# A recurrent layer with attention and experts: where the low parts, the top-8 chain, the first V and the last output run

## The chip, the cores and the metric

One core of a Trainium2 chip runs the kernel: TensorE (PE), VectorE (DVE), ScalarE (ACT), GpSimd (POOL) and SyncE (SP, which here only issues DMAs). Each takes its instructions in program order and waits on semaphores. The metric is the device time of one execution in microseconds; the profile covers one execution.

## The reference

Tokens: 8 batches of 512 rows of 128. All is float32.

```python
xn = layernorm(x)
# attention: 16 heads of 64, windows of 128 rows, causal, plus 32 chosen rows of each batch
h = xn * rsqrt(mean(xn * xn) + EPS) * norm_w
q, k, v = h @ w_q, h @ w_k, h @ w_v
idx = top_k(h @ scorer_w + scorer_b, 32)            # rows of the batch that all may see
attn = softmax(concat([local scores of the window, scores against k[idx]]))
s = xn + (attn @ [v of the window, v[idx]]) @ w_out
# ffn: a shared expert of width 1024, and 8 routed ones of width 512, top 2, 640 slots each
shared = silu(xn @ sg) * (xn @ su) @ sd
routed = scatter_add(w * (silu(xg @ rg[e]) * (xg @ ru[e])) @ rd[e])
g = silu(shared + routed)
out = x + s * g
```

## The kernel before

The program has three stages, each a block of its own: no engine begins a stage before all have ended the one before it. B = 8 batches, W = 4 windows of P = 128 rows, G = 4 groups of HG = 4 heads, E = 8 experts. A float32 product that must be exact enough is made of three (`product`, lines 182 to 184): every operand is split into a high part (a copy rounded to the matmul's format) and a low part (the rest, by a subtraction).

**Stage 1** (`stage1`) does layernorm, routing and the shared expert. DVE normalises batch by batch: `ln_a` (statistics, L425 to L431), `ln_b` (the root's refinement, L415 to L443, after a first guess by a power on POOL, `root_guess` and `norm_guesses`), `ln_d` (the rows, L458). PE turns the rows (L705), ACT copies them (L634, high part L635), DVE makes their low part (`turned_low`, L466). PE first computes the logits (L728), then for each of 8 column blocks j of the shared weights gate and up products, and one block later the down product (L697); ACT takes silu (L656), DVE multiplies (`silu_up`, L530). The shared weights wsg and wsu come in two halves; ACT makes their high parts (L626) and POOL their low parts (`low_parts`, L350), the first pair between its first two powers. POOL later scatters the rows to the experts' slots in DRAM.

**Stage 2** (`stage2`) runs the experts. Expert e has 8 sub-steps s of six products (gate, then up) of 128x320; after sub-step 1 PE does the down products of the expert before (40 instructions, L1109) and turns the next one's rows (L1090). ACT takes silu (L896), DVE multiplies (L1006). Experts 0, 1, 6 and 7 are written out, 2 to 5 run in a loop on PE, ACT and DVE. Beside the sub-steps runs a chain that finds each batch's 32 highest scores and gathers their rows: `turn_scores` (PE, expert 0), `take_scores`, `keep_scores` (DVE), four times `greatest` and `strike` (experts 2 to 5, sub-steps 4 and 6), `chosen` (expert 6, sub-step 1), `counted` (a running sum, L957, sub-step 3), `turn_chosen` (PE, sub-step 5, small transposes L1043 and L1047), `as_columns`, one-hot rows, `pick_rows` (PE, expert 7), `take_rows`, `turn_rows`, `take_columns` (hgT), and four `global_keys` (L1076), whose results ACT saves. Two tables `beside` say where each link stands. `global_mask` follows at DVE's end.

**Stage 3** (`stage3`) is the attention, 32 groups one after another. PSUM's eight banks: sx and sy (banks 0, 2 and 1, 3) take the scores of even and odd windows, xb (4, 5) q and the transposes, ob (6, 7) k, V, the values and the output. For group i PE runs: `scores(0)` (two windows), the last transposes, local values (L1313) and, after `scores(1)`, global values (L1323) of group i-1, the projections q and k of group i+1, `turn` 0 (transposes of the quotients of windows 0 and 1, L1351), V of group i+1, `turn` 1. DVE adds the mask and finds the maximum (`mask_scores`, L1450), inverts the sums (L1459), saves q, k, V (L1468 to L1474); ACT takes the exponentials (L1579) and saves transposes and values (L1589, L1585); POOL divides (L1658) and, per batch, gathers the experts' rows (L1667) and weights them (L1713). The stage begins with 64 value products of the chosen rows (`all_global_values`, L1415) in banks 0 to 3, which four ACT copies (L1618) must empty before the first scores, then all six projections of group 0; DVE computes the routing weights (`weights`, L1548 to L1552) before its first mask. After the last group's scores there is no next group: PE does `turn` 0, 24 output products of groups 0 to 2 (`last_output`, L1379, banks 2 and 3), `turn` 1, `turn` 2, values, and the last 8 output products; DVE then finishes each half of the rows with three operations (`finish_half`, L1506 to L1514) and SP stores it.

## Time and profile before

| | us |
|---|---|
| median of three runs | 738.04 (737.62 to 740.91) |
| the profiled execution | 739.25 |
| its span, first to last instruction | 737.3 |
| PE busy | 705.5 (96%) |
| DVE, ACT, POOL busy | 493.4, 421.1, 447.6 |

Stage 1 lasts to 180.6 us, stage 2 to 294.0. "Idle before" in brackets says how long the engine stood still ahead of a row and what ended it. "Granted clock" is TensorE's: 1.00 is 2.4 GHz, 0.50 is 1.2 GHz. PE busy means only that a product was in flight, at whatever clock.

### The profile page before, as it was taken

The page shows a single profiled execution, that of the slowest core. Times are in us where ns is not written, and L with a number is a line of the kernel's source. Part 1 is how long each engine was busy: PE and PEld are TensorE (multiplying, and loading weights), DVE is VectorE, ACT ScalarE, POOL GpSimd, SP SyncE. Part 2 cuts the span into 40 slices and gives each one's busy share as a digit, 9 for nine tenths or more (in the row PEclk, how much of TensorE's full clock was granted, in tenths as well). Part 3 has the DMA queues.
Part 4 walks back from the last instruction along what each step waited for, and adds up shares of the span by engine and source line. Part 5 has one row for each costly group of instructions (what it writes and reads, how often), then busy time and mean ns, then how long its engine had stood idle before and what let it go on. Part 6 is the DMA issues. An engine that isn't in the chain of part 4 may idle for free.

```text
span 737.3 us, 21519 instructions
## 1 busy us (share of the span) xinstructions
PE 705.5 (96%) x7746; PEld 597.3 (81%) x7746; DVE 493.4 (67%) x2083; ACT 421.1 (57%) x1460; POOL 447.6 (61%) x606
## 2 busy tenths in 40 slices
PE   3999999999999998899999999999999999999996
PEld 2888898888999987677877877877887878878865
DVE  5986677654444443678588588588588588686772
ACT  3233333224434323578588598588589588587691
POOL 6685555645423340288768577587587597587571
PEclk9999999999999999999999999999999999999998
DMA  8940000002143410100001001001001010010010
GB/s 193 295 127 26 26 26 26 30 31 82 58 129 105 131 33 24 29 20 13 12 13 38 13 14 38 12 13 38 13 14 37 13 28 24 13 34 16 17 44 15
DMA packets 44612, 34.37 MB, mean 47 GB/s; under 512 B 4704, under 2 KB 39520, under 8 KB 44512
## 3 DMA queue, kind: packets, MB, share of 16 engines
q1 hardware_dynamic: 39552, 23.48, 11.5%
q0 software_dynamic: 4096, 8.40, 4.0%
q8 instruction: 61, 1.00, 0.6%
q10 hardware_dynamic: 864, 1.18, 0.6%
q14 instruction: 39, 0.32, 0.1%
HBM read 20.98 MB, written 12.06 MB: 45 GB/s over the span
## 4 chain that ended last, share of the span: by engine, by line
PE 55%; DVE 2%; ACT 1%; issue 1%; POOL 0%; DVEq 0%
PE bank L1313 8%; PE bank L182 7%; PE bank L1351 7%; PE bank L1364 7%; PE bank L183 6%; PE bank L184 6%; PE bank L1295 4%; PE bank L1323 4%; PE bank L1289 4%; PE bank L1379 1%; ACT ex L1579 1%; DVE late L1487 1%; PE bank L1415 0%; DVE qT L1468 0%; DVE sm L1450 0%
## 5 line engine op out<-in xcount | busy, mean ns | idle before, releaser
L1579 ACT ACTIVATE ex<-sm,nmx 128x160 f32<-128x160 f32 x512 | 211.7, 425 | 7.6 <-DVE nmx L1450 7.4
L1658 POOL TENSOR_TENSOR prob<-ex,rec 128x512 f32<-128x512 f32 x128 | 133.0, 1039 | 97.9 <-DVE rec L1459 97.9
L1450 DVE CUSTOM_DVE_ANT_0 sm<-bank,maskb 128x160 f32<-128x160 f32 x512 | 133.4, 321 | 29.5 <-PE bank L1295 13.1
L1589 ACT ACTIVATE pT<-bank 128x512 f32<-128x512 f32 (+1 forms) x160 | 74.7, 508 | 101.9 <-PE bank L1351 101.8
L1579 ACT ACTIVATION_READ_ACCUMULATOR ex<-sm,nmx 128x1 f32 x512 | 101.4, 198 | 0.0
L656 ACT ACTIVATE sil<-bank 128x512 f32<-128x512 f32 x64 | 38.3, 598 | 103.4 <-PE bank L184 102.8
L340 POOL DMA_INDIRECT xg_dram<-xn_all,dest_all x64 | 64.7, 1011 | 29.9 <-issue 17.6
L1667 POOL DMA_INDIRECT g_st<-eo_dram,gd x64 | 62.6, 979 | 20.9 <-issue 13.0
L697 PEld LDWEIGHTS bank<-wsd,acts 128*128 128x128 f32 x512 | 67.1, 192 | 6.4 <-DVE acts L530 1.5
L530 DVE TENSOR_TENSOR acts<-sil,bank 128x512 f32<-128x512 f32 x64 | 43.9, 687 | 41.9 <-PE bank L184 34.3
L1006 DVE TENSOR_TENSOR acte<-sile,bank 128x320 f32<-128x320 f32 x64 | 30.8, 482 | 57.1 <-ACT sile L896 57.0
L697 PE MATMUL bank<-wsd,acts 128*128 128x128 f32 x512 | 68.0, 276 | 0.4 <-DVE acts L530 0.4
L1313 PE MATMUL bank<-pT,vv 128*64 128x128 f32 x1024 | 63.5, 276 | 0.0
L1351 PEld LDWEIGHTS bank<-ident,prob 64*128 64x128 f32 x1024 | 39.7, 138 | 26.3 <-issue 22.0
L1313 PEld LDWEIGHTS bank<-pT,vv 128*64 128x64 f32 x1024 | 55.5, 136 | 2.4
L1295 PE MATMUL bank<-kT,qT 64*64 64x160 f32 x1024 | 56.9, 296 | 0.0
L1351 PE MATMUL bank<-ident,prob 64*128 64x64 f32 x1024 | 52.7, 232 | 2.8 <-POOL probg L1658 1.7
L1658 POOL TENSOR_TENSOR probg<-ex,rec 128x128 f32<-128x128 f32 x128 | 55.0, 430 | 0.0
L1364 PE MATMUL bank<-wo,oT 128*128 128x128 f32 x448 | 51.7, 276 | 0.2 <-DVE kT L1470 0.2
L1364 PEld LDWEIGHTS bank<-wo,oT 128*128 128x128 f32 x448 | 50.5, 192 | 0.7 <-issue 0.3
L896 ACT ACTIVATE sile<-bank 128x320 f32<-128x320 f32 x64 | 28.2, 440 | 39.8 <-PE bank L184 36.3
L1289 PE MATMUL bank<-kT,qT 64*64 64x96 f32 x1024 | 47.5, 255 | 3.1 <-DVE nmx L1450 3.1
(231 smaller groups left out, 1736.1 us busy)
## 6 DMA issues: line engine op xcount, KB each, us to landing
xg_dram<-zeros SPq DMA_DIRECT2D x1, 2560.0 KB, 10.8
xgr<-xg_dram SPq DMA_DIRECT2D x8, 320.0 KB, 3.6
eo_dram<-late SPq DMA_DIRECT2D x8, 320.0 KB, 2.8
...
xg_dram<-xn_all,dest_all POOLq DMA_INDIRECT x64
```

The source lines that it names most:

```text
L340: pool.indirect_dma_start(out=xg_dram, out_offset=bass.IndirectOffsetOnAxis(ap=dest_all[:, c, k, w:w + 1], axis=0), in_=xn_all[:, c, w, :] ...
L697: t = pe.matmul(down[:, w * D:(w + 1) * D], acts[:, j % 2, w * P:(w + 1) * P], wsd[:, j, :], start=(j == 0 and w == 0), stop=(j == SB - 1) ...
L1289: pe.matmul(banks[w % 2][m0:m0 + HP, blk * KEYS + k0:blk * KEYS + k0 + HP + NG], qT[par][r0:r0 + 64, blk, w * P + m0:w * P + m0 + HP], kT[ ...
L1295: t = pe.matmul(banks[w % 2][m0:m0 + HP, blk * KEYS:(blk + 1) * KEYS], qT[par][r0:r0 + 64, blk, w * P + m0:w * P + m0 + HP], kT[par][r0:r0 ...
L1313: pe.matmul(ob[p][r0:r0 + HD, w * P:(w + 1) * P], vv[par][:, w, HOME[c] * HD:(HOME[c] + 1) * HD], pT[:, w, c, :], start=(w == 0), stop=Fal ...
L1351: t = pe.transpose(turn_banks[k][h][:, (n * HG + c) * HP:(n * HG + c + 1) * HP], src, ident[rows, rows])
L1364: t = pe.matmul(ob[0][:, w * D:(w + 1) * D], oT[:, g, f, w * P:(w + 1) * P], wo[:, g, f, :], start=(g + f == 0), stop=(g == G - 1 and f == 1))
L1450: t = dve.tensor_tensor_reduce(out=sm[w % 2][:, c0 + c, :], in0=o[:, c * KEYS:(c + 1) * KEYS], in1=maskb[:, w, :], scale=-1.0, scalar=BIG, ...
L1579: t = act.activation(ex[w % 2][:, c, :], sm[w % 2][:, c, :], ACT.Exp, bias=nmx[w % 2][:, c:c + 1], scale=-1.0, accum_out=ssum[w % 2][:, c: ...
L1589: act.activation(turned_to(k, h), turned_from(k, h), ACT.Copy).then_inc(turn_evac[k][h], 1)
L1658: t = pool.tensor_tensor(dst[:, w, :, :], ex[w % 2][:, :, k0:k1], rec[w % 2][:].unsqueeze(2).to_broadcast([P, HG, k1 - k0]), ALU.mult)
L1667: pool.indirect_dma_start(out=g_st[:, k, w, :], out_offset=None, in_=eo_dram, in_offset=bass.IndirectOffsetOnAxis(ap=gd[:, k, w:w + 1], ax ...
```

## The change

1. The low parts of the shared weights are computed on DVE (`shared_low`), the first pair ahead of `turned_low` of the first batch, the second pair after the next statistics.
2. The loops of stage 2 on PE, ACT and DVE are written out. `greatest` and `strike` run beside experts 1 to 4, and the links behind them are spread over experts 5 to 7, mostly one or two sub-steps further apart; the masks run beside expert 7. `all_global_values` runs at the end of stage 2.
3. In stage 3 V of group 0 is computed behind the first scores and saved behind the first two masks; `weights` moves into group 1.
4. In the last group the output products of groups 0 to 2 stand ahead of and behind `turn` 0, six pairs each, in banks 0 and 1; all its transposes go through xb. Local values are split in two around `turn` 2. DVE takes half of the copies from ACT, and prepares silu, its product with xn and the sum with x so that two operations per half are left. POOL weights the last gathered rows after the second quotients and not after the fourth.

```diff
...
-                def low_parts(f):
-                    cols = slice(f * HF, (f + 1) * HF)
-                    for k, (w2, w_sb) in enumerate(((wsg2, wsg), (wsu2, wsu))):
-                        pool.wait_ge(ws_high, 2 * f + k + 1)
-                        pool.tensor_tensor(w2[:, 1, cols], w_sb[:, cols], w2[:, 0, cols], ALU.subtract)\
-                            .then_inc(ws_low, 1)
                 root_guess(0)
-                low_parts(0)
...
-                low_parts(1)
...
+                def shared_low(f):
+                    cols = slice(f * HF, (f + 1) * HF)
+                    for k, (w2, w_sb) in enumerate(((wsg2, wsg), (wsu2, wsu))):
+                        dve.wait_ge(ws_high, 2 * f + k + 1)
+                        dve.tensor_tensor(w2[:, 1, cols], w_sb[:, cols], w2[:, 0, cols], ALU.subtract)\
+                            .then_inc(ws_low, 1)
...
+                shared_low(0)
                 turned_low(0, 0)
                 ln_a(1, 1)
+                shared_low(1)
...
-                            if last and i == 1 and s == 7:
-                                save_keys(0)
-                                save_keys(1)
-                body(0, first=True)
-                with act.Fori(1, E // 2 - 1) as r:
-                    body(r)
-                body(E // 2 - 1, last=True)
+                            if last and i == 1 and s in (6, 7):
+                                save_keys(s - 6)
+                for r in range(E // 2):
+                    body(r, first=r == 0, last=r == E // 2 - 1)
...
-                def greatest(r, i):
-                    n = r * 2 + i - 2
+                def greatest(n):
...
-                    settle(dve)
-                    dve.max(top[:], wk8[i][:]).then_inc(top_ready, 1)
...
+                    dve.max(top[:], wk8[n % 2][:]).then_inc(top_ready, 1)
...
-                beside = {(0, 0, 5): [take_scores], (0, 0, 6): [keep_scores],
-                          (E // 2 - 1, 0, 1): [chosen], (E // 2 - 1, 0, 3): [counted],
-                          (E // 2 - 1, 0, 5): [as_columns, lambda: one_hot(0)],
-                          (E // 2 - 1, 0, 6): [lambda: one_hot(1)],
-                          (E // 2 - 1, 0, 7): [lambda: one_hot_scaled(0)], (E // 2 - 1, 1, 0): [lambda: one_hot_scaled(1)],
-                          (E // 2 - 1, 1, 3): [take_rows], (E // 2 - 1, 1, 5): [take_columns]}
+                beside = {(0, 5): [take_scores], (0, 6): [keep_scores], (5, 1): [chosen], (5, 3): [counted],
+                          (5, 7): [as_columns], (6, 0): [lambda: one_hot(0)], (6, 1): [lambda: one_hot(1)],
+                          (6, 4): [lambda: one_hot_scaled(0)], (6, 5): [lambda: one_hot_scaled(1)],
+                          (7, 1): [take_rows], (7, 3): [take_columns], (7, 5): [lambda: global_mask(0)],
+                          (7, 6): [lambda: global_mask(1)]}
+                for n in range(NG // 8):
+                    beside[1 + n, 4] = [lambda n=n: greatest(n)]
+                    beside[1 + n, 6] = [lambda n=n: strike(n)]
...
-                with dve.Fori(1, E // 2 - 1) as r:
-                    body(r)
...
-                for f in range(2):
-                    global_mask(f)
...
+                for r in range(E // 2):
+                    body(r, last=r == E // 2 - 1)
...
-                beside = {(0, 0, 4): turn_scores, (E // 2 - 1, 0, 5): turn_chosen,
-                          (E // 2 - 1, 1, 2): pick_rows, (E // 2 - 1, 1, 4): turn_rows,
-                          (E // 2 - 1, 1, 6): lambda: global_keys(0), (E // 2 - 1, 1, 7): lambda: global_keys(1)}
+                def all_global_values():
+                    pe.wait_ge(eact_ready, E * STEPS)
...
+                beside = {(0, 4): turn_scores, (5, 6): turn_chosen, (7, 0): pick_rows, (7, 2): turn_rows,
+                          (7, 5): lambda: global_keys(0), (7, 6): lambda: global_keys(1)}
...
+                all_global_values()
...
-            last_bank = (sx[1], sy[1])
+            last_bank = (sx[0], sy[0])
...
+            def banks_of(i, k):
+                return xb if i == B * G - 1 else turn_banks[k]
...
+                            if i == 1:
+                                pe.wait_ge(a_evac, USES)
...
+                    if i == B * G - 1:
+                        wait_turned(pe, (k - 1) % len(RUNS), i if k == 0 else i + 1)
...
+                def last_output(h, gs):
...
-                        pe.wait_ge(sx_read, B * G * W)
-                        pe.wait_ge(sy_read, B * G * W)
-                    for h in range(2):
-                        for w in range(2 * h, 2 * h + 2):
-                            for g in gs:
-                                for f in range(2):
-                                    pe.wait_ge(o_evac, ((B - 1) * G + g) * 2 + f + 1)
...
+                        pe.wait_ge((sx_read, sy_read)[h], B * G * W - 1)
+                    for w in range(2 * h, 2 * h + 2):
+                        for g in gs:
+                            for f in range(2):
+                                pe.wait_ge(o_evac, ((B - 1) * G + g) * 2 + 2)
...
+                    if first and g == 0:
+                        project(0, 0, (4, 5))
...
+                    if not after_it:
+                        last_output(0, range(G - 1))
                     turn(b, g, 0)
-                    if last and g == G - 1:
-                        last_output(range(G - 1))
+                    if not after_it:
+                        last_output(1, range(G - 1))
...
-                def all_global_values():
...
-                all_global_values()
-                project(0, 0, range(USES))
+                project(0, 0, range(4))
...
+                values_local(B - 1, G - 1, (0, 1))
                 turn(B - 1, G - 1, 2)
-                values_local(B - 1, G - 1)
+                values_local(B - 1, G - 1, (2, 3))
                 values_global(B - 1, G - 1)
-                last_output((G - 1,))
+                for h in range(2):
+                    last_output(h, (G - 1,))
...
+                ll = Chain(dve, lastc, 4)
+                def prepare_silu(b):
+                    ll.round(0)
+                    dve.wait_ge(ef_ready, b + 1)
+                    ll.link(dve.scalar_tensor_tensor(ff, ef[:], 1.0, ff, ALU.add, ALU.mult))
+                    ll.link(dve.tensor_scalar(ff, ff, 0.5, None, ALU.mult))
+                def prepare_sum(b):
+                    ll.link(dve.tensor_tensor(ss, ff, xn_all[:, b, :, :], ALU.mult))
+                    dve.wait_ge(xf_loaded, B * PIECES * DMA)
+                    ll.link(dve.tensor_tensor(x_fin[:], ss, x_fin[:], ALU.add))
...
                     dve.wait_ge(out_done, n + 1)
                     v = slice(2 * h, 2 * h + 2)
                     dve.tensor_tensor(ss[:, v, :], last_bank[h][:, 0:2 * D].rearrange("p (w d) -> p w d", w=2),
-                                      xn_all[:, b, v, :], ALU.add).then_inc(out_read, 1)
-                    dve.wait_ge(out_read, n + 1)
-                    dve.wait_ge(silu_ready, B)
-                    dve.scalar_tensor_tensor(ss[:, v, :], ss[:, v, :], 0.5, ff[:, v, :], ALU.mult, ALU.mult)\
-                        .then_inc(prod_ready, 1)
+                                      ff[:, v, :], ALU.mult).then_inc(prod_ready, 1)
                     dve.wait_ge(prod_ready, n + 1)
...
+                    if first and g == 0:
+                        take(0, 0, (4, 5))
+                    if first and g == 1:
+                        weights()
...
-                    turned_high(b, g)
+                    if after_it:
...
+                    if not after_it:
+                        turned_high(b, g, 0)
...
-                take(0, 0, range(USES))
-                weights()
+                take(0, 0, range(4))
...
-                for part in ("ff", "ff+", "silu"):
+                for part in ("ff", "ff+"):
                     finish(B - 1, part)
+                turned_high(B - 1, G - 1, 1)
+                prepare_silu(B - 1)
+                turned_high(B - 1, G - 1, 2)
+                prepare_sum(B - 1)
+                dve.wait_ge(pv_done, B * G * 2)
+                dve.tensor_copy(oT[:, G - 1, 1, :], ob[1][:]).then_inc(o_evac, 1)
...
-                    for h in range(2):
+                    for h in range(1 if last and g == G - 1 else 2):
...
-                for h in range(2):
-                    save_turned(B - 1, G - 1, 2, h)
-                for f in range(2):
-                    save_values(B - 1, G - 1, f)
+                tanh_part(B - 1)
+                save_turned(B - 1, G - 1, 2, 0)
+                save_values(B - 1, G - 1, 0)
...
+                def weigh(b):
+                    pool.wait_ge(gathered, (b + 1) * (2 * W * DMA))
...
+                        if w == 1 and last and g == G - 1:
+                            weigh(b)
...
```

DVE at the start of stage 1, first before and then after the change. wsg and wsu are the shared weights (one row per low part), xnT is turned_low, BN_STATS begins the second batch's statistics.

```order
L441 TENSOR_TENSOR t<-t,mv 128x4
L442 TENSOR_SCALAR var<-t 128x4
L443 TENSOR_SCALAR var<-t 128x4
L458 TENSOR_SCALAR xn_all<-xn_all,mv,rstd 128x128 x4
L610 TENSOR_TENSOR rs<-rs,normw 128x1
L466 TENSOR_TENSOR xnT<-xnT 128x512
L425 BN_STATS st<-xn_all 128x6 x4
L429 BN_AGGR mv<-st 128x2 x4
L431 TENSOR_SCALAR var<-mv 128x4
```

```order
L434 TENSOR_SCALAR var<-t 128x4
L449 TENSOR_SCALAR xn_all<-xn_all,mv,rstd 128x128 x4
L609 TENSOR_TENSOR rs<-rs,normw 128x1
L529 TENSOR_TENSOR wsg<-wsg 128x512
L529 TENSOR_TENSOR wsu<-wsu 128x512
L457 TENSOR_TENSOR xnT<-xnT 128x512
L416 BN_STATS st<-xn_all 128x6 x4
L420 BN_AGGR mv<-st 128x2 x4
L422 TENSOR_SCALAR var<-mv 128x4
L529 TENSOR_TENSOR wsg<-wsg 128x512
L529 TENSOR_TENSOR wsu<-wsu 128x512
```

Four low parts now stand on DVE, two ahead of turned_low and two behind the statistics.

PE where stage 2 ends (the branches) and stage 3 begins, before and after. wde is the last down product, wv with hgT the value products of the chosen rows, wq the first projection, kT with qT the scores, wv with hTs the V projection.

```order
L184 MATMUL bank<-xgT,wue 128x320
L1076 MATMUL bank<-hgT,wk 128x256 x6
L1109 MATMUL bank<-wde,acte 128x128 x20
L1730 UNCONDITIONAL_BRANCH
L1242 UNCONDITIONAL_BRANCH
L1415 MATMUL bank<-wv,hgT 32x256 x32
...
L184 MATMUL bank<-wv,hTs 128x256
L1289 MATMUL bank<-kT,qT 64x96 x4
L1295 MATMUL bank<-kT,qT 64x160 x4
```

```order
L1064 MATMUL bank<-hgT,wk 128x256 x4
L1109 MATMUL bank<-wde,acte 128x128 x20
L1075 MATMUL bank<-wv,hgT 32x256 x32
L1755 UNCONDITIONAL_BRANCH
L1245 UNCONDITIONAL_BRANCH
L183 MATMUL bank<-hTs,wq 128x512
...
L185 MATMUL bank<-hTs,wk 128x512
L1294 MATMUL bank<-kT,qT 64x96 x4
L1300 MATMUL bank<-kT,qT 64x160 x4
L183 MATMUL bank<-wv,hTs 128x256
```

The value products moved ahead of the change of stage, and V of group 0 behind the first scores.

PE in the last group, from its last-but-one global values to the end, before and after. prob and probg are the quotients that are turned, wo with oT the output products, vv and vgbd local and global values.

```order
L1323 MATMUL bank<-pT,vgbd 128x512 x2
L1351 MATMUL bank<-ident,prob 128x64 x16
L1379 MATMUL bank<-wo,oT 128x128 x24
L1351 MATMUL bank<-ident,prob 128x64 x16
L1351 MATMUL bank<-ident,probg 128x64 x8
L1313 MATMUL bank<-pT,vv 64x128 x16
L1323 MATMUL bank<-pT,vgbd 128x512 x2
L1379 MATMUL bank<-wo,oT 128x128 x8
```

```order
L1329 MATMUL bank<-pT,vgbd 128x512 x2
L1383 MATMUL bank<-wo,oT 128x128 x12
L1356 MATMUL bank<-ident,prob 128x64 x16
L1383 MATMUL bank<-wo,oT 128x128 x12
L1356 MATMUL bank<-ident,prob 128x64 x8
L1319 MATMUL bank<-pT,vv 64x128 x8
L1356 MATMUL bank<-ident,prob 128x64 x8
L1356 MATMUL bank<-ident,probg 128x64 x8
L1319 MATMUL bank<-pT,vv 64x128 x8
L1329 MATMUL bank<-pT,vgbd 128x512 x2
L1383 MATMUL bank<-wo,oT 128x128 x8
```

The 24 output products stand around the first transposes instead of behind them, and half of the local values ahead of the last transposes.

DVE behind the last group's masks, before and after. pT is a copy of transposes, late holds the routed sum and then silu, oT a copy of values.

```order
L1440 COPY pT<-bank 128x8x64
L1459 RECIPROCAL rec<-ssum 128x4
L1481 TENSOR_TENSOR late<-g_st 128x512
L1484 TENSOR_TENSOR late<-late,ffn_all 128x512
L1491 SCALAR_TENSOR_TENSOR late<-ef,late 128x512
L1506 TENSOR_TENSOR late<-bank,xn_all 128x256
L1510 SCALAR_TENSOR_TENSOR late<-late 128x256
L1514 TENSOR_TENSOR o_fin<-late,x_fin 128x256
```

```order
L1458 RECIPROCAL rec<-ssum 128x4 x2
L1439 COPY pT<-bank 128x8x64
L1480 TENSOR_TENSOR late<-g_st 128x512
L1483 TENSOR_TENSOR late<-late,ffn_all 128x512
L1439 COPY pT<-bank 128x4x64
L1506 SCALAR_TENSOR_TENSOR late<-ef,late 128x512
L1507 TENSOR_SCALAR late<-late 128x512
L1439 COPY pT<-bank 128x8x64
L1511 TENSOR_TENSOR late<-late,xn_all 128x512
L1513 TENSOR_TENSOR x_fin<-late,x_fin 128x512
L1587 COPY oT<-bank 128x512
L1521 TENSOR_TENSOR late<-bank,late 128x256
L1524 TENSOR_TENSOR o_fin<-late,x_fin 128x256
```

Two more copies of transposes and one of values stand on DVE, and each half ends in two operations in place of three.

## Rows read from the trace of the kernel before

**Rows 1.** The page: busy us, share of the span, instructions.

```profile
PE 705.5 (96%) x7746; PEld 597.3 (81%) x7746; DVE 493.4 (67%) x2083; ACT 421.1 (57%) x1460; POOL 447.6 (61%) x606
```

**Rows 2.** TensorE's waits: line, whom for, us in total, times, longest.

```profile
PE bank L1289 <- DVE nmx L1450: 3.1, 1, 3.1
PE bank L1351 <- POOL probg L1658: 1.7, 2, 1.2
...
PE bank L1043 <- DVE sel L957: 1.3, 1, 1.3
...
PE bank L1076 <- DVE hgT L982: 0.6, 1, 0.6
```

**Rows 3.** Timeline, start: start us, length us, engine, line, operation, tiles.

```profile
6.89 1.25 POOL L350 TENSOR_TENSOR wsg<-wsg 128x512 fp32r<-128x512 f32 x1
6.93 1.24 DVE L415 TENSOR_TENSOR t<-yv 128x4 f32<-128x4 f32 x1 [1.17 <-POOL yv L313]
...
9.93 0.63 ACT L626 ACTIVATE wsu<-wsu 128x512 fp32r<-128x512 f32 x1 [0.96 <-DMA wsu<-in_L_ffn_su]
...
11.39 0.15 DVE L610 TENSOR_TENSOR rs<-rs,normw 128x1 f32<-128x1 f32 x1
...
13.48 1.85 PE L728 MATMUL bank<-rs,xnT 128*128 128x9 f32 x8 [0.78 <-ACT xnT L634]
...
13.86 1.44 DVE L466 TENSOR_TENSOR xnT<-xnT 128x512 fp32r<-128x512 f32 x1 [2.32 <-ACT xnT L635]
```

**Rows 4.** Two lines of DVE in the whole span: shortest, median, longest ns.

```profile
L415 DVE TENSOR_TENSOR t<-yv x16: 153/158/1236, 6.9 to 137.9; 128x4 f32<-128x4 f32 x8, 128x8 f32<-128x8 f32 x8
...
L466 DVE TENSOR_TENSOR xnT<-xnT x8: 678/684/1440, 13.9 to 150.2; 128x512 fp32r<-128x512 f32 x8
```

**Rows 5.** Timeline, end of the loop's first round, and the running sum.

```profile
227.14 0.31 PE L183 MATMUL bank<-xgT,wue 128*128 128x320 f32 x1
227.29 0.31 PE L184 MATMUL bank<-xgT,wue 128*128 128x320 f32 x1
227.59 0.41 PE L182 MATMUL bank<-xgT,wge 128*128 128x320 f32 x1
...
262.23 1.76 DVE L957 TENSOR_TENSOR_SCAN sel<-onesr,sel 8x512 f32<-8x512 f32 x1
```

**Rows 6.** Timeline, end of stage 2 and first group.

```profile
293.64 0.38 SPq L819 DMA_DIRECT2D eo_dram<-late  x1
...
294.43 1.28 ACT L1615 ACT_TABLE_LOAD   x1 [0.81 <-PEq L1730]
...
294.46 3.66 PE L1415 MATMUL bank<-wv,hgT 128*32 128x256 f32 x64 [1.65 <-PEq L1730]
...
302.20 1.40 DVE L1474 COPY vv<-bank 128x512 f32<-128x512 f32 x2 [0.39 <-PE bank L184]
...
304.82 0.32 DVE L1450 CUSTOM_DVE_ANT_0 sm<-bank,maskb 128x160 f32<-128x160 f32 x1 [0.19 <-DVE wts L1552]
```

**Rows 7.** Stretch: length, PE, PEld, DVE, ACT, POOL busy, granted clock, DMA, GB/s.

```profile
717.60:721.00 3.40, 3.40 (x18) 3.40 (x18) 0.38 (x2) 1.54 (x7) 3.15 (x5) 0.51 0.11 29
```

**Rows 8.** Timeline, last group.

```profile
712.89 1.13 PE L1323 MATMUL bank<-pT,vgbd 64*128 64x512 f32 x4
...
714.30 1.06 ACT L1585 ACTIVATE oT<-bank 128x512 f32<-128x512 f32 x2
...
716.62 7.25 PE L1379 MATMUL bank<-wo,oT 128*128 128x128 f32 x48
...
720.31 1.89 POOL L1713 TENSOR_TENSOR g_st<-g_st,wts 128x1024 f32<-128x1024 f32 x1
...
725.06 0.46 PE L1351 MATMUL bank<-ident,prob 64*128 64x64 f32 x8 [0.79 <-ACT pT L1589]
...
732.24 3.33 SPq L1238 DMA_DIRECT2D out<-o_fin  x6
```

**Rows 9.** Chain of what ended last: 32 output products of another batch.

```profile
358.96 7.36 PE bank L1364 x64
```

121 lines of the change are left out of this document (55 added, 66 removed).

## The prediction

> **What bounds the kernel now.** I read first the busy shares: TensorE works 705.5 of 737.3 us [rows 1], so time can only be won where it stands still or runs at the lower clock. Then TensorE's waits, longest first [rows 2], to see after whom it stands; then the timeline of the stretches where those waits lie: the start [rows 3], the expert stage [rows 5], its end with the first attention group [rows 6], and the last group [rows 8]. The table of stretches [rows 7] shows TensorE at a granted clock of 0.51 (1.2 GHz) for 3.4 us in the last group; it was so in two more places, for 3.3 us after the wait for sel and for 3.2 us after the wait of 3.1 us. Elsewhere PE runs nearly without a gap, so what an edit wins in these places should arrive at the end as it is.
>
> **Part 1, low parts of the shared weights.** While POOL subtracts the first two low parts (1.25 us each, from 6.89), two operations of DVE on 4 numbers a partition take 1.24 us and, the next one, 1.19 [rows 3]; the usual length is 0.158 [rows 4]. They are in the chain that normalises the first rows. With POOL out of the way they take 0.16 each, and all behind them comes 2.1 us earlier: the rows, the transposes, ACT's copies. ACT's fourth high part ends at 10.56 [rows 3] and the first copy of the turned rows would want to start at 10.65, so ACT just keeps up. PE's first shared product stands behind the logits, which end at 13.48 + 1.85 = 15.33 [rows 3] and now at 13.25. DVE does two low parts (0.69 each, the usual length of such an operation [rows 4]) between the rows and turned_low, from 9.45 to 10.85, where it would otherwise wait for ACT until 11.8. turned_low took 1.44 us beside POOL's third low part [rows 3]; it takes 0.69 and ends at 12.5, ahead of the logits. The other two low parts (1.4 us) follow the next statistics, and DVE is through at 16.3, just before the first shared product needs it at 16.35. **Term A: 2.1 us.** Bounds: 0.6, if DVE, nearly full in this batch, falls behind by its 1.4 us; 2.8, if TensorE's slow first products end sooner. I take 2.1, since the rows add up to it.
>
> The two-input operation at 11.39 takes 0.15 us while POOL's power runs [rows 3], so I charge no contention there. The Trainium skill, GPSIMD Engine Reference, section Specifications, says that GpSimd's SBUF interfaces contend with Vector instructions that have two SBUF inputs. By that rule the second pair of low parts would stand behind the power that POOL starts in the same moment (1.0 us), and A would be 1.1 and the result 729.6.
>
> **Part 2, the expert stage.** TensorE waits 1.3 us for sel and 0.6 for hgT [rows 2], and likewise 0.5 for hgr and 0.2 at the keys. The chain from the top-8 to the keys now has one to two sub-steps more between its links; a sub-step is six products of 0.147, 0.88 us. For hgr, hgT and the keys that suffices: 1.2 us less. For sel it doesn't. What it waits for is the running sum, 1.76 us on DVE from 262.23 [rows 5]; while that runs DVE can't do the product of sub-step 4, without which the `up` products of sub-step 6 can't start. PE would stop at 263.32 instead of 262.88 and go on at 264.4: 1.1 us in place of 1.25, and after it come the same 1.4 us of tiny transposes, so I leave the lower clock that follows as it is. One-hot rows in two successive sub-steps (0.68 + 0.49 of DVE in 0.88) cost 0.3; the loops' end, 0.30 from one product to the next instead of 0.15 [rows 5], gives 0.2 with what goes in and out of the loop. The masks move in front of two products of expert 7, but eight key products behind these cover them. **Term C: 0.1 + 1.2 - 0.3 + 0.2 = 1.2 us.** Bounds: -0.5 (unrolled code) and 2.7 (the lower clock doesn't come; 3.2 us of it cost 1.5).
>
> **Part 3, into the attention stage.** Before, the stage opens 0.4 us after SP's last issue (293.64 + 0.38), PE does its 64 value products (3.66 us) and then the projections [rows 6]. Now these products start at 292.8, beside ACT's saves and SP's store, and end at 296.5 with PE the last to arrive. With the same 0.4 us the stage opens at 296.95, and q and k (3.0 us) end at 300.0. But the scores need the banks of the four value copies, which ACT can start only now: table load 1.28 [rows 6], exponential 0.2, copies 2.4, so 300.8. Scores take 1.1, and DVE's first mask starts at 302.1 instead of 304.82 [rows 6]: 2.7 us earlier, where the V projection and DVE's weights no longer stand in front. V goes behind the scores (1.4 us, to 303.4), the second scores start at 304.2, so the wait of 3.1 us [rows 2] shrinks to 0.8. V's two copies (1.40 on DVE [rows 6]) now follow the first two masks and end at 305.55; the third masks start there, as they did 2.7 us later before, so nothing is lost. The weights' 1.1 us go into the second group, where DVE stood 1.25 us at that place for ACT. The lower clock hid behind POOL: the first transposes wait for POOL's second quotients, which also come 2.7 us earlier. **Term B: 2.7 us.** Bounds: 1.2, if the lower clock comes again and now does hold up the transposes; 3.3, if the stage opens at once.
>
> **Part 4, the last group.** PE reaches its transposes at 714.02 (712.89 + 1.13 [rows 8]), waits 0.5 and 1.2 us for POOL [rows 2] and runs 24 output products from 716.62 in 7.25 us [rows 8], 3.4 of them at the lower clock [rows 7]. At full clock 32 take 7.36 [rows 9], so 24 take 5.5. Now twelve go first: four at 714.0, then they wait for ACT's saves (714.30 + 1.06 [rows 8]), rest to 717.3; transposes 0.64; the other twelve to 720.7. The third transposes start there instead of 723.87: 3.1 us earlier, since the waits and the lower clock both go. POOL's weighting (1.89 us [rows 8]) now stands before the third quotients, which come 0.7 later, at 719.4, still ahead. Behind it: these transposes end at 721.2, ACT and DVE save them side by side under half of the local values (1.0), and the last transposes start at 722.15 instead of 725.06 [rows 8]. DVE does silu (0.69 + 0.43, from 722.35, when ACT's tanh is through) before its half of the copies, which ends at 724.3; the last local values wait 1.0 us for it. Global values 724.8 to 725.9; both saves side by side until 726.65, where ACT did one after the other (1.06 [rows 8]); four products 1.0; then two operations (0.42 each) per half instead of three. The first half goes to SP at 728.8 instead of 732.24 [rows 8]; the stores, one after the other on SP, and their landing follow as before. **Term D: 3.4 us.** Bounds: 1.7, if the lower clock comes anyway; 3.9, if DVE's copies aren't late.
>
> **Sum.** 2.1 + 1.2 + 2.7 + 3.4 = 9.4 us. Span 737.3 - 9.4 = 727.9; the profiled execution took 739.25, 1.95 more than its span, so 729.85; it lay 1.2 above the median of the runs (738.04): 728.6.
>
> **Rivals.** (1) The lower clock comes again in the first and the last group. For it: it fell here after waits of 1.3 to 3.1 us, and 0.8 to 1.1 remain in each place. Against: the wait of 1.6 us before 294.46 [rows 6], with dense work around it, brought no fall. B 1.2, D 1.7, A and C as above: 6.2, gives 731.8. (2) It doesn't come at the sel wait either: C 2.7, total 10.9, gives 727.1; with the upper ends of B and D 726. (3) No change: DVE falls behind (A 0.6), C -0.5, B and D at their lower ends: 3.0, gives 735.0. (4) Slower: PE, ACT and DVE run the middle experts from straight code, two experts' more of instructions to fetch, while weights are being loaded. Experts are 12.34 us apart now; if each of six lost over 2.2 us on the fetch, 13 us would go and the result pass 741.7. Against: stage 1 and the attention stage are straight code, and the list of waits has none there that the fetch would explain. (5) It doesn't do what it says: the last gathers aren't there at 716.1, when POOL now wants them; before, it wanted them at 720.31 [rows 8]. Then the quotients stand behind them; 2 us late would give 730.6.
>
> **Chances.** The forecast (727 to 730.5) 0.50, a tenth of that by the rule of part 1; rival 1, and mixtures with 5, 0.26; rival 2 0.10; rival 3 0.10; rival 4 0.04. 0.5% (3.7 us) is about what a measurement can tell from no change: faster by more 0.86, within it 0.10, slower 0.04. The range from 725.0 to 733.5 holds the first three.
>
> **What would show it.** Right: the two short operations of DVE at 0.16 us, first product at 13.3; a wait near 1.1 us at the `up` product of sub-step 6 of expert 5, none for hgr and hgT; first mask 9.3 us after the last down product's end instead of 12.0; no clock of 0.5 behind it and none in the last output products; 14.8 us from the end of PE's last-but-one global values to the first store instead of 18.2. Wrong: a first product later than 14.5, DVE later than PE in the first batch, the 0.5 clock back in the last group, or new gaps of PE between the experts.

## The result, and the profile after

The changed kernel takes 729.03 us, the median of four executions (727.92 to 729.18); the kernel before took 737.83 in the same comparison. The ratio is 0.9872, with a 95% interval of 0.9839 to 0.9905: 1.3% faster, more than the 0.5% that a measurement can tell. The forecast was 728.6 (725.0 to 733.5). The profiled execution took 728.96 with a span of 727.2.

The page, busy shares, against [rows 1]:

```profile
PE 702.6 (97%) x7746; PEld 594.2 (82%) x7746; DVE 496.4 (68%) x2091; ACT 419.1 (58%) x1457; POOL 442.1 (61%) x602
```

PE's busy time fell by 2.9 us, the span by 10.1. The number of its instructions is the same; 1.44 of the 2.9 us lie in stretch B of the table below and 1.42 in stretch D, where the kernel before had the lower clock and the changed one has not. So they are products that now run at the full clock; the other 7.2 us are waits. The list of TensorE's waits, against [rows 2] (line, whom for, us in total, times, longest), its longest but for the start and the two changes of stage:

```profile
PE bank L729 <- ACT xnT L635: 1.3, 1, 1.3
PE bank L183 <- DVE acte L1002: 0.9, 2, 0.6
PE bank L1383 <- DVE oT L1587: 0.9, 1, 0.9
PE bank L1294 <- DVE kT L1469: 0.8, 1, 0.8
PE bank L183 <- DVE kT L1469: 0.8, 1, 0.8
PE bank L1319 <- DVE pT L1439: 0.8, 1, 0.8
PE bank L1294 <- DVE nmx L1449: 0.7, 1, 0.7
```

None exceeds 1.3 us, and except for the first all of them are for DVE. The waits for POOL's quotients (1.7 us) are gone.

To see where the 10.1 us come from I measure stretches between the same points of both traces; then what happened earlier in the program drops out (the "last down products" are the last expert's 40):

| stretch | before | after | gain | forecast |
|---|---|---|---|---|
| A: DVE's first statistics (4.19 in both) to the first product of stage 2 (181.74, 179.99) | 177.55 | 175.80 | 1.75 | 2.1 (0.6 to 2.8) |
| C: to the start of the last down products (288.19, 284.91) | 106.45 | 104.92 | 1.53 | 1.2 (-0.5 to 2.7) |
| B: to q of the third attention group (320.85, 313.93) | 32.66 | 29.02 | 3.64 | 2.7 (1.2 to 3.3) |
| to the last-but-one global values (712.89, 705.98) | 392.04 | 392.05 | 0.0 | 0 |
| D: to the first store of the end (732.24, 722.18) | 19.35 | 16.20 | 3.15 | 3.4 (1.7 to 3.9) |

The gains sum to 10.1; behind the first store both kernels take 5.04 us. The sum of 9.4 came close because two terms were too high and two too low; B lies outside its own bounds. That the long stretch agrees to 0.01 us is partly luck: in the twelve traces of the experiments, none of which edits it, it takes 392.16 to 392.97. So differences of less than 1 us are read from the other stretches, not from whole executions.

**The start.** Timeline after (start, length, engine, line, operation, tiles, idle before and its releaser), against [rows 3]:

```profile
6.92 0.16 DVE L406 TENSOR_TENSOR t<-yv 128x4 f32<-128x4 f32 x1 [1.17 <-POOL yv L314]
7.12 0.16 DVE L407 TENSOR_TENSOR t<-t,var 128x4 f32<-128x4 f32 x1
...
9.51 0.63 ACT L627 ACTIVATE wsg<-wsg 128x512 fp32r<-128x512 f32 x1 [1.67 <-DMA wsg<-in_L_ffn_sg]
10.69 0.63 ACT L627 ACTIVATE wsu<-wsu 128x512 fp32r<-128x512 f32 x1 [0.55 <-DMA wsu<-in_L_ffn_su]
...
11.95 1.85 PE L729 MATMUL bank<-rs,xnT 128*128 128x9 f32 x8 [1.35 <-ACT xnT L635]
13.65 0.77 PE L183 MATMUL bank<-xnT,wsg 128*128 128x512 f32 x1
```

The two short operations went from 1.24 and 1.19 to 0.16, and the turned rows are there 2.1 us earlier. But ACT's fourth high part starts at 10.69 and not at 9.93 as in [rows 3], since its weights landed later, and ACT's copy of the rows stands behind it. That is where 0.4 us stayed: the first shared product starts at 13.65 and not at 13.25.

**The expert stage.** Timeline after, the running sum and the `up` product of sub-step 6 of expert 5:

```profile
248.15 1.20 DVE L951 TENSOR_TENSOR_SCAN sel<-onesr,sel 8x512 f32<-8x512 f32 x1
...
249.79 0.41 PE L183 MATMUL bank<-xgT,wue 128*128 128x320 f32 x1 [0.56 <-DVE acte L1002]
```

Stretch after: length, PE busy, granted clock, DMA share, GB/s.

```profile
250.00:256.00 6.00, 6.00 (x41) 0.72 0.53 162
```

The lower clock still comes with the small transposes (0.72 over 6 us is 3.4 us at half the clock). The waits for hgr and hgT are gone, the one at the `up` product is 0.56 us. A second one of 0.37 us stands at 266.57, where DVE makes the scaled one-hot rows.

**Into attention.** Timeline after, against [rows 6]:

```profile
289.47 3.66 PE L1075 MATMUL bank<-wv,hgT 128*32 128x256 f32 x64
...
293.48 0.47 PE L183 MATMUL bank<-hTs,wq 128*128 128x512 f32 x1 [0.35 <-PEq L1755]
...
297.32 0.40 PE L1294 MATMUL bank<-kT,qT 64*64 64x96 f32 x8 [0.83 <-DVE kT L1469]
...
298.57 0.33 DVE L1449 CUSTOM_DVE_ANT_0 sm<-bank,maskb 128x160 f32<-128x160 f32 x1 [1.35 <-PE bank L1300]
...
300.71 0.40 PE L1294 MATMUL bank<-kT,qT 64*64 64x96 f32 x8 [0.66 <-DVE nmx L1449]
...
306.18 0.39 PE L183 MATMUL bank<-wv,hTs 128*128 128x256 f32 x1 [0.76 <-DVE kT L1469]
```

The wait of 3.1 us is 0.66, and no lower clock follows. Two waits are new: the first scores wait 0.83 us for DVE's copy of k, and V of the second group (the last row) 0.76 us for the next one.

**The last group.** Timeline after, against [rows 8]:

```profile
705.98 1.13 PE L1329 MATMUL bank<-pT,vgbd 64*128 64x512 f32 x4
...
711.13 2.94 PE L1383 MATMUL bank<-wo,oT 128*128 128x128 f32 x24
714.01 0.46 PE L1356 MATMUL bank<-ident,prob 64*128 64x64 f32 x8
...
717.47 0.66 PE L1319 MATMUL bank<-pT,vv 128*64 128x128 f32 x8 [0.75 <-DVE pT L1439]
...
720.08 2.05 PE L1383 MATMUL bank<-wo,oT 128*128 128x128 f32 x16 [0.89 <-DVE oT L1587]
...
722.18 3.33 SPq L1241 DMA_DIRECT2D out<-o_fin  x6
```

Half of the 24 output products take 2.9 us at full clock, where all 24 took 7.25.

### The profile page after: what moved, and what is told of

It reads as the page before. It is cut to its first block, busy times and chain, and to the rows that moved or that the text cites. A ratio compares the mean times of both kernels' runs of the same rounds, so it can differ in the third digit from the quotient of the medians.

```text
span 727.2 us, 21377 instructions
## 1 busy us (share of the span) xinstructions
PE 702.6 (97%) x7746; PEld 594.2 (82%) x7746; DVE 496.4 (68%) x2091; ACT 419.1 (58%) x1457; POOL 442.1 (61%) x602
## 3 DMA queue, kind: packets, MB, share of 16 engines
q10 hardware_dynamic: 864, 1.18, 0.6%
q8 instruction: 63, 1.03, 0.6%
## 4 chain that ended last, share of the span: by engine, by line
PE 55%; DVE 2%; ACT 1%; issue 0%; DVEq 0%
PE bank L1319 8%; PE bank L183 7%; PE bank L1356 7%; PE bank L1369 7%; PE bank L184 6%; PE bank L185 6%; PE bank L1300 5%; PE bank L1329 5%; PE bank L1294 4%; ACT ex L1601 1%; PE bank L1383 1%; DVE late L1486 1%; DVE qT L1467 0%; DVE kT L1469 0%; DVE sm L1449 0%
```

## The experiments

The kernels are the changed one with one edit, except that experiment 8 adds an edit to that of 7 and the last joins three. Each is read by the stretches of the table. In these comparisons the kernel before had medians of 738.7 to 739.2.

### 1. The low parts on POOL again

```diff
                 root_guess(0)
+                low_parts(0)
                 norm_guesses(0)
...
+                low_parts(1)
...
-                shared_low(0)
...
-                shared_low(1)
```

> The changed kernel with part 1 undone: the four low parts of the shared weights are POOL's again, the first two between its two first powers. Theory (a two-input operation of POOL holds up two-input operations of DVE): the two short operations of DVE at 6.9 us take 1.24 and 1.19 us again instead of 0.16, the rows come 2.1 us later, the first shared product starts at 15.4 instead of 13.65, the stage ends 1.75 later (180.6 instead of 178.9) and nothing behind it changes: span 727.2 + 1.75 = 728.9. Rival (the start was long because POOL's second power stood behind the low parts on its own queue): the two short operations stay at 0.16, POOL's second power starts at 9.4 instead of 8.44, the first product at 14.6, span 728.2.

Measured: median 731.25 (729.85 to 732.08). POOL and DVE at the start:

```profile
7.50 1.25 POOL L351 TENSOR_TENSOR wsg<-wsg 128x512 fp32r<-128x512 f32 x1
7.54 1.24 DVE L416 TENSOR_TENSOR t<-yv 128x4 f32<-128x4 f32 x1 [1.17 <-POOL yv L314]
8.72 1.25 POOL L351 TENSOR_TENSOR wsu<-wsu 128x512 fp32r<-128x512 f32 x1
8.81 1.19 DVE L417 TENSOR_TENSOR t<-t,var 128x4 f32<-128x4 f32 x1
```

Each DVE operation ends 0.03 us after POOL's, whenever it began. x arrived 0.6 us later in this execution (first statistics at 4.80); from there stretch A is 182.40 - 4.80 = 177.6, as before. The rival's sign didn't come. The theory holds: against the changed kernel's 175.80 term A is 1.8 us. (Whole executions differ by 2.2; the long stretch, which the edit doesn't touch, is 0.9 us longer in this profile.)

In the nine traces that have the changed start, A is 175.25 to 176.21, so the term lies between 1.4 and 2.3. What moves it is the landing of the last weights. The fourth high part starts 5.74 us behind DVE's first statistics in the trace of before, 6.50 in that of the changed kernel, and 5.86 and 5.89 (experiments 3 and 5) to 6.88 (experiment 11) in the others of the nine; with 5.9 us A is 175.25, with 6.88 it is 176.21. From the first shared product to stage 2 it takes 166.3 to 166.4 us in all fourteen traces. The 9.93 on which the forecast rested was an early landing.

### 2. Copies on POOL instead

```diff
                 root_guess(0)
+                for k, w_sb in enumerate((wsg, wsu)):
+                    pool.wait_ge(ws_high, k + 1)
+                    link(pool.tensor_copy(h_st[:].rearrange("p w d -> p (w d)"), w_sb[:, 0:HF]))
                 norm_guesses(0)
```

> The changed kernel with two more operations on POOL between its two first powers: copies with one input of 128x512 into a tile that is free then, where the low parts had stood; their results are used by nobody. It is asked whether any work of POOL beside DVE's short two-input operations holds these up, or only work with two inputs. Theory (only two inputs in SBUF on both sides): the two short operations of DVE at 6.9 us keep 0.16 us each; POOL's second power starts late if the copies end after 8.44. Rival (any operation of POOL that reads or writes as much): they take as long as the copies' rest, 0.6 to 1.2 us each, and the rows come 1 to 2 us later than 3.1 us behind the first statistics' end.

Measured in one execution, of 728.77 us; POOL and DVE at the start:

```profile
7.16 0.60 POOL L349 COPY h_st<-wsg 128x512 f32<-128x512 f32 x1
7.21 0.57 DVE L409 TENSOR_TENSOR t<-yv 128x4 f32<-128x4 f32 x1 [1.17 <-POOL yv L314]
7.82 0.16 DVE L410 TENSOR_TENSOR t<-t,var 128x4 f32<-128x4 f32 x1
7.91 0.61 POOL L349 COPY h_st<-wsu 128x512 f32<-128x512 f32 x1
8.01 0.53 DVE L411 TENSOR_SCALAR t<-t 128x4 f32<-128x4 f32 x1
```

The theory falls. A copy on POOL holds DVE as a subtraction does, until it ends; the operation between the two copies takes 0.16. And the third row of DVE has one input and is held too. Together this is 0.8 us in the chain, less than the 1 to 2 us of the rival. The rule of the Trainium skill, GPSIMD Engine Reference, section Specifications, names DVE instructions with two SBUF inputs and those in a two-port mode; these rows agree, if the single-input one counts as one of the second kind. The power on POOL is different: the low parts of 0.68 us run beside it at their usual length in the trace after (9.36 and 9.96, beside the power from 8.44 to 10.10).

### 3. The chain at its old places

```diff
-                beside = {(0, 5): [take_scores], (0, 6): [keep_scores], (5, 1): [chosen], (5, 3): [counted],
-                          (5, 7): [as_columns], (6, 0): [lambda: one_hot(0)], (6, 1): [lambda: one_hot(1)],
+                beside = {(0, 5): [take_scores], (0, 6): [keep_scores], (6, 1): [chosen], (6, 3): [counted],
+                          (6, 5): [as_columns, lambda: one_hot(0)], (6, 6): [lambda: one_hot(1)],
...
-                beside = {(0, 4): turn_scores, (5, 6): turn_chosen, (7, 0): pick_rows, (7, 2): turn_rows,
+                beside = {(0, 4): turn_scores, (6, 5): turn_chosen, (7, 2): pick_rows, (7, 4): turn_rows,
```

> The changed kernel with every link of the top-8 chain, the masks and the saves of the keys at the places they had before; stage 2 stays written out, the value products stay at its end. The last down product starts at 284.9 us in the changed kernel. Theory (the spreading earned part 2): the waits of TensorE for sel (1.3), hgr (0.5) and hgT (0.6) are back in place of 0.57 and 0.37, so the last down product starts 1.4 us later, at 286.3; the masks, 4 us of DVE behind its last product, are then beside 40 down and 64 value products and cost nothing: span 728.6. Rival (the loops' ends earned it): it starts at 285.0, span 727.3. Second rival (the masks are late): as the theory, but the stage's end waits for DVE, 0.5 us more, span 729.1.

Measured: median 729.24 (729.08 to 730.60). The waits are back:

```profile
PE bank L1032 <- DVE sel L952: 1.3, 1, 1.3
...
PE bank L1066 <- DVE hgT L977: 0.6, 1, 0.6
PE bank L1055 <- DVE hgr L973: 0.5, 1, 0.5
```

Yet the last down products start at 284.85, as in the changed kernel, which by itself is what the first rival said. The waits can't be free, though; what went in their place is the lower clock: it didn't come in the profiled execution. (Of the four, three took 729.08 to 729.35 us at a mean clock of 0.999 or 1.000, and one 730.60 at 0.997.) The next experiment, whose stage 2 is exactly the changed one, gives the missing case. Stretch C:

| | with the lower clock | without |
|---|---|---|
| before | 106.45 | |
| old places, loops written out | | 104.82 |
| changed | 104.92 | 103.64 |

So in the changed kernel the lower clock costs 104.92 - 103.64 = 1.28 us, and the spreading earns 104.82 - 103.64 = 1.18. These are single traces; with the stage of the changed kernel C is 104.68 to 104.92 in six traces that have the lower clock, and 103.64, 103.66 and 104.03 in three that don't.

What is left for the loops can be read product by product, since before and old places have the same products in the same order. The old places are 0.21 us ahead when the small transposes begin, 0.18 of it won at the end of the loop's first round [rows 5], and 1.63 ahead at the next down products; nothing is added behind that. So the loops' end earned 0.21 us, and the lower clock cost 1.42 here. In the changed kernel it costs 1.28, because the slow products take 0.19 off the next wait (0.37 us instead of 0.56). The theory holds; its number was missed because the clock differs from one execution to the next. Of the eleven traces in which TensorE waits at this place, seven show the lower clock behind it and four don't.

### 4. V and the weights in front

```diff
                     scores(b, g, 0)
-                    if first and g == 0:
-                        project(0, 0, (4, 5))
...
-                project(0, 0, range(4))
+                project(0, 0, range(USES))
...
-                take(0, 0, range(4))
+                take(0, 0, range(USES))
+                weights()
```

> The changed kernel with all six projections of the first group ahead of the first scores and the routing weights ahead of DVE's first mask; the value products stay at the end of stage 2. It is asked whether the lower clock behind the long wait costs time. DVE starts its first mask 2.0 us later (300.5 instead of 298.6), TensorE waits 2.6 to 2.7 us instead of 0.66 for it before the second scores. Theory (the lower clock costs): behind that wait the granted clock is 0.5 again for 3.2 us, the twelve q and k products take 4.5 instead of 2.95 us, TensorE comes late to the first transposes and V, and the third scores' group starts 2.7 us later than 308.19: span 729.9. Rival (it is hidden, as the prediction had it): the clock falls but the group starts 2.0 later, span 729.2. Second rival (no fall of the clock): 1.3 to 2.0 later, span 728.5 to 729.2, and the products take 2.95.

Measured: median 729.87 (729.83 to 730.89). The wait, and the clock behind it:

```profile
PE bank L1294 <- DVE nmx L1447: 3.0, 1, 3.0
```

```profile
302.00:305.00 3.00, 3.00 (x8) 0.54 0.01 3
```

From q of group 0 to q of group 1 it takes 9.92 us instead of 8.27, 1.65 more: the wait is 2.39 longer, and of the 0.83 ahead of the first scores only 0.1, now ahead of V, is left. From q of group 0 to q of group 2 it takes 22.79 instead of 20.45, 2.34 more. The difference of 0.7 is the lower clock: PE is busy 1.44 us longer, and of these the wait of 0.76 for k ahead of V takes up a half, since it is gone. The rest isn't hidden. The theory is right in that, and too high by 0.4 in the sum (it had 2.7); the forecast's claim that this clock hid behind POOL is refuted. The trace of before shows why, POOL first, then PE:

```profile
310.61 0.40 POOL L1658 TENSOR_TENSOR probg<-ex,rec 128x128 f32<-128x128 f32 x1
```

```profile
312.50 0.71 PE L1351 MATMUL bank<-ident,prob 64*128 64x64 f32 x16
```

POOL's second quotients of the first group were there at 311.0, 1.5 us before TensorE came from its slow products. The transposes waited for nobody. No run has the long wait without the lower clock.

### 5. The value products in stage 3

```diff
                 down(E - 1, 1, E // 2 - 1)
-                all_global_values()
...
+                all_global_values()
                 project(0, 0, range(4))
```

> The changed kernel with the 64 value products of the chosen rows at the beginning of stage 3 again, ahead of q and k; V of the first group stays behind the first scores, the weights in the second group. It is asked how part 3 divides. With V and the weights in front the third group's projections came 2.3 us later; of the 3.6 us that the stretch won, 1.3 should be the value products'. Theory (at the stage's opening the wait for ACT's last save, SP's last issue and the change itself stands uncovered again): TensorE's last down product ends at 289.5 us, the stage opens 1.6 later, the 3.66 us of products follow, q starts at 294.8 instead of 293.48, and all behind it 1.3 later: span 728.5. Rival (a part is hidden, since ACT's table load of 1.28 us and DVE's copies now have cover): 0.5 to 0.8 later, span 727.8.

Measured: median 729.32 (729.13 to 730.33).

```profile
291.05 3.66 PE L1411 MATMUL bank<-wv,hgT 128*32 128x256 f32 x64 [1.65 <-PEq L1754]
```

The 1.65 us in front of the stage are back, in place of 0.35 ahead of q. From the start of the last down products to q of group 1 it takes 18.15 us instead of 16.84: 1.31, the theory's number. The two halves of part 3 are 2.34 and 1.31, together 3.65, the measured 3.64.

### 6. All 24 output products behind the transposes

```diff
-                    if not after_it:
-                        last_output(0, range(G - 1))
                     turn(b, g, 0)
                     if not after_it:
+                        last_output(0, range(G - 1))
                         last_output(1, range(G - 1))
```

> The changed kernel with all 24 output products of groups 0 to 2 behind the first transposes of the last group, as before; banks, copies, split values, POOL's weighting and the short end stay as changed. Theory (the lower clock was the larger half of what part 4 won): TensorE waits 0.5 and 1.2 us for POOL's quotients, the granted clock falls to 0.5 behind these waits for 3.4 us, the 24 products take 7.2 us from about 709.6, and the third transposes start at 716.9 instead of 714.0: span 727.2 + 2.8 = 730.0. Rival (only the waits counted, the fall of the clock hung on something else): the products take 5.5 us, the transposes start at 715.2, and part of this is cover for DVE, which is late there anyway: span 728.0 to 728.4.

Measured: median 730.99 (730.86 to 732.25). The products, and the clock in their first half:

```profile
710.49 6.89 PE L1383 MATMUL bank<-wo,oT 128*128 128x128 f32 x48
```

```profile
710.00:713.40 3.40, 3.40 (x22) 0.53 0.31 84
```

Stretch D is 725.48 - 706.52 = 18.96 us instead of 16.20: in this profile the order alone is 2.76 of the 3.15 us, as the theory said (2.8). The copies shared with DVE, the split values, the earlier weighting and the shorter end bring 0.4 together; they weren't taken apart. The profiled execution is the slowest of the four by 1.2 us, at a clock of 0.995 where the others had 0.998, and the median lies 1.96 above that of the changed kernel. So a fall of the clock was probably spared in the other three, here or in the expert stage; which of the two no run shows.

### 7. The running sum earlier

```diff
-                beside = {(0, 5): [take_scores], (0, 6): [keep_scores], (5, 1): [chosen], (5, 3): [counted],
+                beside = {(0, 5): [take_scores], (0, 6): [keep_scores], (5, 1): [chosen, counted],
```

> The changed kernel with the running sum (1.20 us of DVE) after sub-step 1 of expert 5, right behind the marks it sums, instead of after sub-step 3; the small transposes stay behind sub-step 6. It is asked what the wait of 0.57 us costs and whether the lower clock hangs on it: of six traces of kernels with a wait at this place four show a granted clock of 0.5 behind it, for 3.2 us (1.3 us of time), two don't. Theory (the wait isn't the cause, the small transposes on 8 rows are enough): the wait goes, 0.57 us, and the lower clock still comes in some executions. Rival (the wait makes it): no execution has it. From the start of stage 2 to the last down product it takes 104.9 us in the changed kernel with the lower clock, 103.6 without; here 104.3 or 103.1. Span 726.6 or 725.4.

Measured: median 726.51, four executions from 726.36 to 726.64, ratio 0.9829 (0.9812 to 0.9845). The stretch behind the small transposes:

```profile
250.00:256.00 6.00, 6.00 (x57) 1.00 0.54 166
```

Both waits on DVE's product are gone from the list, and the profile has no lower clock here; that the other three executions have none either is taken from their agreement, all four within 0.3 us at a mean clock of 0.999. The rival holds. Stretch C is 102.26 us, 0.8 less than expected for that case. Product by product against the trace of experiment 4, whose stage 2 is the changed one without the lower clock, 0.81 us are won at the first wait (itself 0.56) and 0.57 at the second. That second one was DVE's scaled one-hot rows standing behind POOL: in the trace of experiment 4 the second of these operations starts 0.8 us behind a subtraction of POOL and takes 1.38 us; here it starts 0.23 ahead of it and takes 0.70. POOL's subtraction takes 1.62 us in both, where 1.27 is usual, since in both an operation of DVE was ahead of it. Which engine waits is a matter of who comes first. The small transposes alone, 1.5 us of them, didn't bring the clock down; with the wait ahead of them it came down in part of the executions.

### 8. The transposes in four pieces

```diff
-                beside = {(0, 4): turn_scores, (5, 6): turn_chosen, (7, 0): pick_rows, (7, 2): turn_rows,
+                beside = {(0, 4): turn_scores, (5, 4): lambda: turn_chosen(0, (0, 1)), (5, 5): lambda: turn_chosen(0, (2, 3)),
+                          (5, 6): lambda: turn_chosen(1, (0, 1)), (5, 7): lambda: turn_chosen(1, (2, 3)),
```

> As the one with the early running sum, and the twelve small transposes of the marks and counts stand in four pieces of three behind sub-steps 4 to 7 of expert 5 instead of in one behind sub-step 6; the copies of columns follow one sub-step later, both one-hot operations stand behind sub-step 1 of expert 6 (beside the down products), and the scaled ones behind sub-steps 4 and 6. Theory (what makes the clock fall is a stretch without full products): with 0.5 us in place of 1.4 us of small work at a time it never falls; with the waits of 0.57 and 0.37 gone too, stage 2 to the last down product takes 103.6 - 0.9 = 102.7 us, in every execution, span 725.0. Rival (four pieces cost more than one, since every piece drains and refills the engine, 0.1 to 0.2 us each): 103.1 to 103.4, span 725.5.

Measured: median 727.58 (727.53 to 727.61), 1.1 us slower than the one before it. Stretch C is 102.98 instead of 102.26. When the fourth piece is through, TensorE is 1.01 us behind experiment 7: 0.48 is a new wait of the first piece for DVE's low part of the next rows, and 0.53 is what three more pieces cost, nearly 0.2 each; 0.3 comes back in the next expert. The columns also come later and meet POOL's work, as the rows of DVE and POOL show:

```profile
256.94 2.85 DVE L962 TENSOR_TENSOR gm_all<-iota_g,selc 128x512 f32<-128x512 f32 x2
```

```profile
256.52 1.28 POOL L856 TENSOR_TENSOR wue<-wue 128x512 fp32r<-128x512 f32 x1
257.74 1.50 POOL L842 CAST wv<-wv 128x1024 fp32r<-128x1024 f32 x1
```

Two operations that take 1.3 us alone took 2.85. But they lie beside TensorE's 40 down products, and it falls no further behind there: this cost nothing. The rival holds with the price it gave, 0.1 to 0.2 us for a piece, and the wait comes on top.

### 9. ACT's copies of the first rows ahead of the fourth high part

```diff
                 high_parts(0)
-                high_parts(1)
+                high_parts(1, (0,))
                 turned(0, 0)
+                high_parts(1, (1,))
```

> The changed kernel with ACT's two copies of the first turned rows between the third and the fourth high part of the shared weights instead of behind the fourth, for which ACT waits for its DMA. Theory (ACT, held by that DMA, bounds the first batch now): the first copy starts at 10.65 instead of 11.23 us, the logits, DVE's low part and the first product come 0.55 us earlier, and so does the rest: the start of stage 2 lies 175.25 us behind DVE's first statistics instead of 175.8. Rival (DVE bounds the first batch: in two of five traces TensorE, at full clock early, waited 1.03 us for DVE's routing mask and was no sooner through): DVE has gained nothing where the second low parts wait for the fourth high part, now 1.1 us later, at 12.4; no change, or up to 0.2 slower.

Measured: median 728.07 (726.98 to 728.90). ACT's copy, then PE:

```profile
10.42 0.60 ACT L636 ACTIVATE xnT<-bank 128x512 f32<-128x512 f32 x1 [0.48 <-PE bank L708]
```

```profile
12.86 0.78 PE L183 MATMUL bank<-xnT,wsg 128*128 128x512 f32 x1
```

Stretch A is 179.19 - 3.98 = 175.21 instead of 175.80. The copies came first as the theory said, and against the changed kernel's profile it is worth 0.6 us; DVE's chain begins with the same copies and moves with them. But experiments 3 and 5 have 175.25 without this edit, because their last weights landed early (experiment 1). What the edit takes away is the dependence on this landing: it is worth from nothing to 1.0 us, and experiment 12 has 175.22 again. The lower median is no measure of it, as this profile also lacks the lower clock of the expert stage.

### 10. Another order of DVE at the end

```diff
-                    ll.link(dve.tensor_scalar(ff, ff, 0.5, None, ALU.mult))
...
                 turned_high(B - 1, G - 1, 2)
+                prepare_half(B - 1)
                 prepare_sum(B - 1)
                 dve.wait_ge(pv_done, B * G * 2)
                 dve.tensor_copy(oT[:, G - 1, 1, :], ob[1][:]).then_inc(o_evac, 1)
+                prepare_x(B - 1)
```

> The changed kernel with another order on DVE behind the last group's masks: the first operation of silu, the copy of the third transposes, the half, the product with xn, the copy of the values, the sum with x (before: both of silu, the copy, the product and the sum, the values). Theory (the wait of 0.75 us for DVE's copy is that of a copy that starts 0.5 us after its transposes end): the copy starts at 716.15 instead of 716.63, the wait shrinks to 0.27, DVE is free when the global values end, the first output half starts 0.5 us earlier, and so does the first store: 15.7 us behind the last-but-one global values instead of 16.2, span 726.7. Rival (DVE's sum with x, 0.69 us, now stands between the values' copy and the first half and is not covered by the 1.0 us of products): the first half ends as before, span 727.2.

Measured: median 728.20 (727.46 to 728.68). The wait is half as long:

```profile
717.13 0.66 PE L1319 MATMUL bank<-pT,vv 128*64 128x128 f32 x8 [0.39 <-DVE pT L1439]
```

Stretch D is 15.91 us instead of 16.20: 0.3 of the 0.5 expected. DVE's copy starts at 716.29, right behind silu's first operation (715.46, 0.69), and no longer behind both.

### 11. One copy of V on ACT

```diff
                     if first and g == 0:
-                        take(0, 0, (4, 5))
+                        take(0, 0, (5,))
...
+                act.wait_ge(a_done, 5)
+                act.activation(vv[0][:, 0:2, :].rearrange("p w e -> p (w e)"), project_bank(4, False)[:], ACT.Copy)\
+                    .then_inc(a_evac, 1)
```

> The changed kernel with the first of V's two copies of group 0 on ACT, which is idle there for 2.75 us until its first exponential, instead of on DVE. Theory (DVE bounds this stretch): DVE starts the third masks 0.6 us earlier, the copies of the next q and k end 0.6 earlier, the wait of 0.76 us for DVE's k shrinks to 0.2: the third group's projections come 28.4 us after the last down product instead of 29.0, span 726.6. Rival (ACT's exponentials bound it, and the copy of 0.6 us delays them): ACT's first exponential starts at 299.75 instead of 299.67 and ends the fourth window's as before; the V projection waits for DVE less, the first transposes wait for POOL instead; no change, 727.2.

Measured: median 728.95 (728.50 to 730.44). From the last down products to q of the third group it takes 29.20 us instead of 29.02, and the waits stay at 0.66 and 0.8: no gain, as the rival said. DVE got 0.6 us free and spent 0.43 of them waiting for ACT's exponentials; its third masks start 12.4 us behind the end of the down products in both kernels.

### 12. Three edits together

Experiments 7, 9 and 10 in one kernel.

> The changed kernel with the three edits that won alone: the running sum after sub-step 1 of expert 5, ACT's copies of the first turned rows ahead of the fourth high part, and the other order of DVE at the end. Theory (they lie in three stretches that don't meet): the terms add. The early sum alone gave 726.5; the start adds 0.6, the end 0.3: 725.6, every execution without a lower clock between 250 and 256 us, 1.8% below the kernel before. Rival (the first batch's end is set by DVE's routing mask, and the start's gain is lost in some executions): 726.0 to 726.3.

Measured: median 725.54, five executions from 725.34 to 725.73; before 738.74; ratio 0.9817 (0.9801 to 0.9834). The terms add: A is 175.22, C 102.13 and D 15.92 us. It lies 3.5 us below the changed kernel's median, and its executions spread by 0.4 us where those of before spread by 3.5.

## Why the prediction was right, and where it wasn't

- **What bounds the kernel.** That only TensorE's waits and its lower clock could be won was right: the stretch of 392 us between the third group and the last, which has next to none of either, kept its length.
- **A, 2.1, measured 1.75.** The price of DVE's two held operations was right (experiment 1). "ACT just keeps up" was the step that failed: it took the landing of the last weights from a single trace, 5.74 us behind the first statistics, and in the changed kernel's profile they are used at 6.50. Where they come at 5.9, as in experiments 3 and 5, ACT does keep up, and A is 2.3. Experiment 9 takes this dependence away. That DVE would not fall behind held.
- **The Trainium skill's rule in part 1** (GPSIMD Engine Reference, Specifications). It would have made A 1.1 by holding DVE's second pair behind POOL's power. The power at 14.64 took 1.30 us and DVE's low parts 0.68 and 0.69 beside it: a power doesn't hold DVE. But for POOL's subtraction the rule describes just what the change removes.
- **C, 1.2, measured 1.53.** The waits for hgr and hgT went, as forecast; that of 0.15 us at the keys stayed. The loops' 0.2 and the one-hot rows' 0.3 were right (0.21 and a wait of 0.37). The term that was mis-sized is the wait at sub-step 6, 0.56 and not 1.1: the running sum takes 1.20 us now. Its 1.76 in [rows 5] had stood for 0.6 us behind a subtraction of POOL that ran until 262.9; the forecast carried the contended price to a place without contention. The sum of the parts hid a second thing, that the lower clock behind this wait is no fixed cost.
- **B, 2.7, measured 3.64.** The first mask came 13.66 us after the start of the last down products and not 16.63, that is 2.97 earlier; the forecast's 2.7 had ACT's four copies of the values as the last to be ready, and it was DVE's k at 297.2, 0.3 us earlier than the forecast had these copies. The other 0.7 is the lower clock. The step "the lower clock hid behind POOL" failed; experiment 4 and POOL's row in it show it. With it the upper bound of 3.3 was too low.
- **D, 3.4, measured 3.15.** The order of products, waits and clock went as written; experiment 6, in its profile, puts 2.76 us on the order alone. The last local values wait 0.75 us for DVE's copy, forecast 1.0; the last output products wait 0.89 for the values, where the working had 0.75.
- **Rivals.** The lower clock came in neither attention place (rival 1). At the sel wait it came in the profiled execution, and in six of the nine traces that have this stage (rival 2 in part). Straight code cost nothing: product by product the written-out stage falls nowhere behind the loops (rival 4, experiment 3). POOL's gathers were in time: it weights them at 709.14, right behind the second quotients (rival 5).
